# Two attention projections as plain fp32 matmuls instead of three fp32r matmuls on split operands

**Trace summary.** How to read it: one execution, slowest core, us unless ns; L and a number is a source line. 1 busy time by engine, 2 the same in 40 slices (tenths; PEclk the granted TensorE clock), 3 DMA queues, 4 the chain that set the end, 5 groups by cost and what they waited for, 6 DMA issues and landing times. The chain is left out here.

```text
span 307.9 us, 4399 instructions
## 1 busy us (share of the span) xinstructions
PE 256.5 (83%) x1511; PEld 223.9 (73%) x1511; DVE 219.2 (71%) x344; ACT 211.4 (69%) x303; POOL 52.7 (17%) x73
## 2 busy tenths in 40 slices
PE   0646944998888999999999999999999898499571
PEld 0235633967867898899899989998999797398551
DVE  6237385038697889769967995899689768956931
ACT  1077433268959869977997799779977893866530
POOL 5010031013001412330233013301330203001000
PEclk9995985799999999999999999999999999989796
DMA  6991090062008001710180108010001000001011
GB/s 188 338 315 30 2 248 0 0 177 73 0 2 247 0 9 48 211 39 18 36 243 4 30 23 247 0 46 9 2 0 54 2 0 0 1 2 53 0 55 53
DMA packets 20950, 21.58 MB, mean 70 GB/s; under 512 B 857, under 2 KB 20675, under 8 KB 20932
## 3 DMA queue, kind: packets, MB, share of 16 engines
q1 hardware_dynamic: 20719, 21.15, 24.4%
q10 hardware_dynamic: 213, 0.20, 0.3%
HBM read 18.10 MB, written 3.24 MB: 69 GB/s over the span
## 5 line engine op out<-in xcount | busy, mean ns | idle before, releaser
L916 PE MATMUL psH<-x_h,w_h 128*128 128x400 f32 x128 | 48.0, 375 | 3.1 <-DVE x_l L610 2.0
L993 PE MATMUL psB<-gl_h,w_h 128*128 128x400 f32 x128 | 47.0, 368 | 2.7 <-ACT gl_h L357 2.7
L451 ACT ACTIVATE kq<-psH,b_q 128x400 int32<-128x400 f32 x64 | 36.7, 600 | 16.1 <-PE psH L916 15.8
L993 PE MATMUL psB<-gl_h,w_l 128*128 128x400 f32 x128 | 45.0, 352 | 0.0
L916 PE MATMUL psH<-x_h,w_l 128*128 128x400 f32 x128 | 44.3, 346 | 0.0
L916 PE MATMUL psH<-x_l,w_h 128*128 128x400 f32 x128 | 44.3, 346 | 0.0
L317 POOL TENSOR_TENSOR vareps<-moments,eps 128x4 f32<-128x4 f32 x16 | 12.6, 789 | 149.3 <-DVE moments L664 149.3
L729 DVE SCALAR_TENSOR_TENSOR g<-kq,g 128x1600 f32<-128x1600 int32 x16 | 33.4, 2086 | 0.9
L357 ACT ACTIVATE gl_h<-kq 128x1600 fp32r<-128x1600 int32 x16 | 24.6, 1540 | 10.8 <-DVE kq L735 10.8
L916 PEld LDWEIGHTS psH<-x_h,w_h 128*128 128x128 f32 x128 | 24.4, 190 | 10.2 <-issue 5.7
L723 DVE TENSOR_TENSOR g<-g 128x1600 f32<-128x1600 f32 x16 | 28.9, 1809 | 2.0 <-ACT g L458 2.0
(11 more groups left out here) (104 smaller groups left out, 544.0 us busy)
## 6 DMA issues: line engine op xcount, KB each, us to landing
xs<-in_x SPq DMA_DIRECT2D x16, 512.0 KB, 6.0
xs<-in_x SPq DMA_DIRECT2D x8, 448.0 KB, 4.2
xs<-in_x SPq DMA_DIRECT2D x8, 384.0 KB, 7.5
out<-o SPq DMA_DIRECT2D x23, 100.0 KB
g<-in_L_ffn_w SPq DMA_DIRECT2D x2, 1024.0 KB, 10.4
seg<-in_L_attn_W_qkv SPq DMA_DIRECT2D x1, 768.0 KB, 9.4
out<-o SPq DMA_DIRECT2D x7, 96.0 KB
out<-o ACTq DMA_DIRECT2D x1, 100.0 KB
```

Of the source, the lines that this page charges most:

```text
L451: nc.scalar.activation(kq[:, q, c % HALF, :], psH[:, c % 2, 0:COLS], ACT.Identity, bias=b1_q[:, c:c + 1], scale=QUANT).then_inc(k_ready, 1)
L916: last = nc.tensor.matmul(dst, lhs(a, c), rhs(b, c), start=(n == 0), stop=(n == len(terms) - 1))
L993: nc.tensor.matmul(dst, w[:, c, d * P:(d + 1) * P], gl_h[:, c, :], start=(c == 0 and w is w2_h), stop=False)
```

**Old kernel.**

| what | value |
|---|---|
| measured time, median of 3 | 310.66 us (310.15 to 310.89) |
| profiled execution, span | 307.9 us |
| PE busy | 256.5 us (83%) |
| PE weight loads busy | 223.9 us (73%) |
| DVE busy | 219.2 us (71%) |
| ACT busy | 211.4 us (69%) |
| POOL busy | 52.7 us (17%) |
| mean granted TensorE clock | 0.948 |

**Reference program.**

```python
def _L0_attn_ref(x, W_qkv):                 # x: (32, 99, 256) after the low-pass and a layernorm
    qkv = jnp.einsum('bnd,ed->bne', x, W_qkv)
    ...
    attn = jnp.einsum('bnd,bmd->bnm', q * scale, k)
    attn = jax.nn.softmax(attn, axis=-1)
    out = jnp.einsum('bnm,bmd->bnd', attn, v)
    return out
def _L0_ffn_ref(x, w1, b1, w2, b2):         # w1: (256, 1024), w2: (1024, 256)
    h = jnp.einsum('bsd,df->bsf', x, w1) + b1
    h = float2fix(h, MANT_BITS)             # round to multiples of 1/256
    h = pwlin_gelu_basic(h, MANT_BITS, MANT_BITS)
    h = float2fix(h, MANT_BITS)
    out = jnp.einsum('bsf,fd->bsd', h, w2) + b2
    return float2fix(out, MANT_BITS)
h = _L0_tok_ref(x, L0_tok_h0)               # two stride-2 low-pass levels: 375 rows to 99
h = h + _L0_attn_ref(_layernorm(h, axis=-1), L0_attn_W_qkv)
h = h + _L0_ffn_ref(_layernorm(h, axis=-1), L0_ffn_w1, L0_ffn_b1, L0_ffn_w2, L0_ffn_b2)
```

**Change tried.** The operands qk, wv and x1 are no longer split. ScalarE copies qk, wv and x1 out of PSUM once, in fp32; VectorE's three subtractions (qk_l and wv_l once, x1_l for each group) and ScalarE's x1_h copy are gone; TensorE starts on x1_ready. Each product becomes one plain fp32 matmul for each half of the contraction.

```diff
-        qk_h, qk_l = sb("qk_h", [P, DC, D], F32R), sb("qk_l", [P, DC, D], F32R)
-        wv_h, wv_l = sb("wv_h", [P, DC, D], F32R), sb("wv_l", [P, DC, D], F32R)
+        qk, wv = sb("qk", [P, DC, D]), sb("wv", [P, DC, D])
...
-            def split_x1(n):
+            def copy_x1(n):
 
                 act.wait_ge(xt_done[0], n.n + 1)
                 after(act, s_done, n.n)
-                copy(x1_h[:, :, :].rearrange("p c (k l) -> p (c k) l", l=BLOCK), packed(psB[:, :, :]))
                 copy(x1[:, :, :].rearrange("p c (k l) -> p (c k) l", l=BLOCK), packed(psB[:, :, :])
                      ).then_inc(x1_ready, 1)
...
-            def split_x1(n):
-                dve.wait_ge(x1_ready, n.n + 1)
-                split_lo(x1_l[:, :, :], x1[:, :, :], x1_h[:, :, :].bitcast(F32)).then_inc(x1l_ready, 1)
-
...
             def values(f):
-                pe.wait_ge(x1l_ready, f.n + 1)
+                pe.wait_ge(x1_ready, f.n + 1)
                 for b in range(GROUP):
-                    last = three_pass(tokens_B[0:PACK, b, :], lambda a, c: x1_parts[a][:, c, b * PACK:(b + 1) * PACK],
-                                      lambda a, c: wv[a][:, c, :])
+                    for c in range(DC):
+                        last = nc.tensor.matmul(tokens_B[0:PACK, b, :], x1[:, c, b * PACK:(b + 1) * PACK],
+                                                wv[:, c, :], start=(c == 0), stop=(c == DC - 1))
                 last.then_inc(v_done, 1)
 
             def queries(f):
                 after(pe, x2l_ready, f.n)
                 for d in range(DC):
-                    last = three_pass(psC[:, d, 0:COLS], lambda a, c: qk[a][:, c, d * P:(d + 1) * P],
-                                      lambda a, c: x1_parts[a][:, c, :])
+                    for c in range(DC):
+                        last = nc.tensor.matmul(psC[:, d, 0:COLS], qk[:, c, d * P:(d + 1) * P], x1[:, c, :],
+                                                start=(c == 0), stop=(c == DC - 1))
                 last.then_inc(t_done, 1)
```

More of the change, by code:

```diff
@@ L142, in audio_layer @@
         x1 = sb("x1", [P, DC, COLS])
-        x1_h, x1_l = sb("x1_h", [P, DC, COLS], F32R), sb("x1_l", [P, DC, COLS], F32R)
         x2_h, x2_l = sb("x2_h", [P, DC, COLS], F32R), sb("x2_l", [P, DC, COLS], F32R)
@@ L192, in audio_layer @@
         lowpass_made = sem("lowpass_made"); qk_mm = sem("qk_mm"); wv_mm = sem("wv_mm")
-        qk_split = sem("qk_split"); wv_split = sem("wv_split"); w1_split = sem("w1_split"); b_made = sem("b_made")
+        qk_made = sem("qk_made"); wv_made = sem("wv_made"); w1_split = sem("w1_split"); b_made = sem("b_made")
         w2_split = sem("w2_split"); w1_squared = sem("w1_squared"); norms_mm = sem("norms_mm")
@@ L202, in audio_layer @@
                 "bn_done", "moments_ready", "vareps_done", "rstd_ready", "xn_ready", "xt_done"))
-        x1_ready = sem("x1_ready"); x1l_ready = sem("x1l_ready"); x2h_ready = sem("x2h_ready")
+        x1_ready = sem("x1_ready"); x2h_ready = sem("x2h_ready")
         x2l_ready = sem("x2l_ready")
@@ L366, in weights @@
                 act.wait_ge(qk_mm, 1)
-                copy(qk_h[:, :, :], psB[:, :, 0:D]).then_inc(qk_split, 1)
+                copy(qk[:, :, :], psB[:, :, 0:D]).then_inc(qk_made, 1)
                 act.wait_ge(wv_mm, 1)
-                copy(wv_h[:, :, :], psH[:, 0, :].rearrange("p (c d) -> p c d", c=DC)).then_inc(wv_split, 1)
+                copy(wv[:, :, :], psH[:, 0, :].rearrange("p (c d) -> p c d", c=DC)).then_inc(wv_made, 1)
                 act.wait_ge(b1_mm, 1)
@@ L484, in first_low_pass @@
                 normalize(n)
-                split_x1(n)
+                copy_x1(n)
                 ff_weights()
@@ L610, in split_lo @@
                 return nc.vector.tensor_tensor(lo, src, hi, ALU.subtract)
[L612 to L617, removed]
             def ff_weights():
                 dve.wait_ge(small_in, 48)
+                dve.wait_ge(cleared, 2)
                 nc.vector.tensor_copy(b2_h[:, :], b2_s[:, :]).then_inc(b_made, 1)
@@ L763, in first_low_pass @@
                 moments_of(n, 0, y[:, n.par, :, :], y_ready)
-                weights()
-                split_x1(n)
                 ff_weights()
@@ L904, in column_norms @@
                 pe.wait_ge(b1_made, 1)
-                pe.wait_ge(wv_split, 2)
+                pe.wait_ge(wv_made, 1)
                 for n in range(2):
@@ L917, in three_pass @@
                 return last
-            x1_parts, x2_parts = (x1_h, x1_l), (x2_h, x2_l)
-            qk, wv, w1s = (qk_h, qk_l), (wv_h, wv_l), (w1_h, w1_l)
+            x2_parts, w1s = (x2_h, x2_l), (w1_h, w1_l)
             def low_pass(n):
@@ L1018, in first_low_pass @@
                 weights()
-                pe.wait_ge(qk_split, 2)
+                pe.wait_ge(qk_made, 1)
                 transposes(n, 0, psB)
@@ L1023, in first_attention @@
                 n, f = k + 2, k + 1
-                pe.wait_ge(wv_split, 2)
+                pe.wait_ge(wv_made, 1)
                 pe.wait_ge(cleared, 3)
-                pe.wait_ge(x1l_ready, 1)
+                pe.wait_ge(x1_ready, 1)
                 queries(f)
```

**Forecast.** TensorE was taken to bound the kernel from the second steady stage on. About 0 and 1.7 for the first two groups, 1.0, four times 1.2, and 1.2 gave 8.7 us more, so 319.5 us, between 316.5 and 322.5.

**Outcome.** Change in run time: +1.4%.

The changed kernel took 314.88 us against 310.40 us, a ratio of 1.0135 with a 95% interval of 1.011 to 1.016: slower by 4.5 us, about half of the 9.1 us (319.5 - 310.4) that was forecast. In two later series, on two different chips, the ratio was 1.0088 (1.0064 to 1.0111), 314.61 against 311.57 us, and 1.013 (1.009 to 1.0171), 315.17 against 311.22.

A forecast was written before the change was run, and what follows sets the result against it.

The forecast's parts named there:

- TensorE sets the steady stages: From the second steady stage on: TensorE busy 29.68 of 29.9 us, so time added there is added to the end.
- The price of a plain fp32 projection: Values and queries of each group on TensorE: 6.6 us in place of 5.2, 1.4 more per group.
- one fp32 matmul is two records: Projections on TensorE: each plain fp32 matmul goes through the array as two, giving 16 records for values, 8 for queries.
- What is given back in a steady stage: TensorE's waits for x_l ahead of values and queries: 0.2 to 0.3 us returned in a steady stage.
- Net 1.2: Steady stage: 1.4 us added by the projections, less 0.2 to 0.3 given back, so 1.2 net.
- The first steady stage: First of the steady stages: 1.0 us added.
- The first two groups: Start: first group about 0, as 1.8 us shorter copy and split pays for slower projections; second costs about 1.7 us.
- The end: Last attention of the kernel: 1.2 us added.
- The other side: Steady stage hangs on VectorE's split loop: eight groups regain 1.8 us against 1.4 added, about 308 us; faster given 0.03.

**Why the direction was right and the size wrong.**

The forecast was 319.5 us, 9.1 more than before; measured were 314.9, 4.5 more. The main cause of the slowdown is TensorE's own time in the projections. In every steady stage the values and queries take 6.14 us instead of 5.22, TensorE is busy for the whole stage, and the removed wait for x1's remainder pays back only about half: the stage grows by 0.54 us, from 29.90 to 30.44. With the split put back and waited for, so that the kind of matmul is all that differs in steady state, a stage took 30.89 us, a price of 0.99. With three fp32r matmuls kept and the remainder's subtraction and the wait for it left out it took 29.41 us, which is what the wait was worth: 0.49. The two give 0.50 net. The four stages from the output transposes of the first steady stage to those of the fifth account for 2.2 us of the slowdown in this way and the last group's projections for about 0.5; the rest lies at the two ends of the kernel, where the granted clock varies from one execution to the next.

- **TensorE sets the steady stages: right.** With both copies and the subtraction still done but waited for by nobody, VectorE was busy 3.9 us longer in 114 us of steady stages and the stage stayed at 30.44 us.
- **The price of a plain fp32 projection, 6.6 us for 5.2, so 1.4 a group: mis-sized, and the step that failed.** It measured 6.14 for 5.22, so 0.92, or the 0.99 above where both kernels restart behind a wait. The forecast took 0.23 us for a record of 256 columns and 0.36 for 400, from the attention output, whose eight records span 1.99 us, with the next work starting after 1.64. The longer span holds the slower first matmul (0.32 us to the next record) and the last one's full latency of 0.38 us. In the new projections a record took 0.216 and 0.336 us. An error of 7% in the long term became one of 40 to 50% in the difference. That one fp32 matmul is two records, counted from eight records for four matmuls, was right: 16 and 8 were found. By the Trainium skill, "FP8 and Floating Point Precision", TensorE Precision Notes, true FP32 takes four passes through the array; 256 x 4 columns at the full 2.4 GHz is 0.427 us as an estimate from that page. The two records measured 0.431, which agrees.
- **What is given back in a steady stage, 0.2 to 0.3 us: too small, 0.45.** That is 30.89 less 30.44 us, with the wait and without it. The profile books 0.22 us as the wait for the remainder, but the whole gap is wider: in the kernel before the last matmul ahead of it starts at 142.17 and the values at 142.73, 0.56 us, where matmuls of that kind otherwise follow at 0.18, and the first matmul behind the gap takes 0.21 us to the next instead of 0.117. Together that is 0.47; the restart costs about as much as the wait. Net 1.2 was forecast, 0.54 was measured, and four such stages are 2.6 us of the forecast's excess.
- **The first steady stage, 1.0: wrong, about 0.** From the second layernorm's transposes ahead of it to its output transposes it took 29.51 us before and 29.44 after. TensorE still waited there, and the longer values and queries fell into those waits: ahead of the queries 1.10 us became 0.43, and for the quantized tile of ScalarE 1.14 became 0.63.
- **The first two groups, 0 and 1.7: 1.1 together, and not shown to be the change's.** The 5.9 us of waits for a remainder ahead of the queries were read as the change's to remove, mostly at the start. Before, 3.1 us of them were for the remainder of the other operand, x2, and after the change 2.5 us of them stay. The first group's new query records took 4.39, 5.46 and 4.91 us from their start to that of the values in three traces, 5.46 where the granted clock was 0.50 (the 1.2 GHz level) throughout; the twelve fp32r matmuls took 3.92 and 4.14. But with three fp32r matmuls kept and the subtraction left out the output transposes of the first steady stage also came 1.1 us later than before, so a shift of that size is there without plain fp32 projections.
- **The end, 1.2: 1.9.** About 0.5 is the last group's projections. The rest is the clock: in the first trace the mean granted clock was 0.66 for 3 us right after TensorE's short waits for the softmax, and the work there took 6.46 us instead of 4.86. In a second trace of the same kernel it did not fall there but near the end, where eight matmuls took 2.85 us instead of 1.65. Whether the change brings these falls is open. In the steady stages the granted clock was 1.00 before and after, so there the clock was not what made the projections longer. By the Trainium skill, "TensorE: Matmul & The Clock Gate", Wait — 56ns, not 53.3ns?, warm matmuls in a row start one after the other at their columns at 2.4 GHz and about 2.5 ns more. The plain fp32 records agree if each is counted as two times its columns (333 + 3 ns for 400). But the fp32r matmul of 400 columns took 0.182 us, where an estimate by that page gives 0.169, and there the measurement decides.
- **The other side, about 308 us if the stage hangs on VectorE's loop: fell.** Taking the subtraction out of that loop gave 0.49 us a stage and not 1.0, and leaving it in without a wait cost none.

The sum of spans is then 1.1 at the start, 4 x 0.54 in the steady stages, and 1.9 at the end, 5.1 us in the means of three traces after and two before, against the forecast's 8.7 (which on the measured 310.66 gives 319.4 and not 319.5). Timed, it was 4.5 us in the first series and 3.0 and 4.0 in two later ones.

**What to carry to other kernels.**

Where an engine is busy all through a stage, price a replacement by start-to-start distances in a long run of the same instruction, never by a group's span divided by its count: a small error in a long term is a large one in the difference. A wait on the bound engine is worth its idle time and the restart behind it, here 0.22 us booked and 0.45 to 0.49 returned. Work taken from engines that are not the bound gave nothing in steady stages, and an operand's name in a list of waits may stand for two tiles of that name.

**What the runs showed of the hardware.**

- At the full clock three fp32r matmuls are dearer than their columns say. An fp32r matmul of 400 columns is followed by the next after 0.182 us and one of 256 after 0.117, which is 2.2 columns per ns, while a plain fp32 record, counted as two times its columns, runs at 2.4 (two times 400 in 0.336 us). So one plain matmul of two records costs 0.672 us against 3 x 0.182 = 0.546, a factor of 1.23.
- At the clock of 0.50 the fp32r matmul of 400 columns takes 0.333 us, which is 400 columns at 1.2 GHz with nothing on top, and a plain record 0.667, so 1.33 us a matmul against 1.0: the factor is the full 4 / 3. The timeline of the kernel before shows the fp32r matmul at the clock of 0.50 and then, from the third row on, faster as the clock rises:

```profile
29.00 0.54 PE L916 MATMUL psC<-x_h,qk_l 128*128 128x400 f32 x1
29.33 0.54 PE L916 MATMUL psC<-x_h,qk_h 128*128 128x400 f32 x1
29.66 0.44 PE L916 MATMUL psC<-x_l,qk_h 128*128 128x400 f32 x1
29.94 0.34 PE L916 MATMUL psC<-x_h,qk_l 128*128 128x400 f32 x1
```

- Equal programs differ at both ends by when the clock rises and falls: the changed kernel reached the output transposes of its first steady stage at 107.26, 108.47 and 107.93 us in three traces, with a mean granted clock of 0.76, 0.68 and 0.72 from 50 to 62 us, and then kept 30.44 us a stage in each.
